# The turn from transform to mix in a spectral convolution kernel: another order of TensorE's column transforms, and products of 64 columns in place of 128

## What was changed

Four things are changed, all between the column transforms and fc.

1. Column transform 1 goes, as transform 0 did, by two products of 64 stationary columns for each image instead of one of 128.
2. Column transform 3 is called half by half: its first half after mix 0, its second between the halves of mix 2. `mix` is called for one half at a time and waits for that half's operand alone.
3. VectorE's list is written in another order: `copy_mixed` calls stand between the operands.
4. The last half mix, (3, 1), goes into two banks: nl 0 to 3 into slot0, nl 4 to 7 into aggp. Each has its own count on `mix_done`; VectorE copies the first, ScalarE the second, and fc waits for the second only ahead of its third group. SyncE's second 16 transfers of x wait for `mix_done` 9 in place of 8.

```diff
-        def mixed_part(ml, xx):
+        def mixed_part(ml, xx, nls=slice(0, 8)):
-            ps = slot[slot_of["mix", ml]][:, 512 * xx:512 * xx + 512]
-            return mixed[:, :, :, 4 * xx + ml, :], ps.rearrange("p (nl b g) -> p nl b g", nl=8, b=B)
+            ps = slot[slot_of["mix", ml]][:, 512 * xx:512 * xx + 512] if nls.start == 0 else aggp[:]
+            return mixed[:, nls, :, 4 * xx + ml, :], ps.rearrange("p (nl b g) -> p nl b g", nl=8, b=B)[:, nls]
...
-                    sp.wait_ge(mix_done, 6 if b == 0 else 8)
+                    sp.wait_ge(mix_done, 6 if b == 0 else 9)
...
             act.wait_ge(mix_done, 7)
             act.activation(*mixed_part(3, 0), ACT.Copy).then_inc(mixed_ready, 1)
+            act.wait_ge(mix_done, 9)
+            act.activation(*mixed_part(3, 1, slice(4, 8)), ACT.Copy).then_inc(mixed_ready, 1)
...
-            for n in range(8):
+            for n in range(6):
                 operand(n)
...
+            copy_mixed(0, 0)
+            copy_mixed(0, 1)
+            operand(6)
+            copy_mixed(1, 0)
+            copy_mixed(1, 1)
+            copy_mixed(2, 0)
...
+            operand(7)
+            copy_mixed(2, 1)
...
-            copy_mixed(3, 1)
+            copy_mixed(3, 1, slice(0, 4))
...
-                    if k:
+                    if k >= 2:
                         last = pe.matmul(ps[:, col:col + 64], y_rows[:, b, f:f + 4, :].rearrange("w g c -> w (g c)"),
                                          const("fwd_w")[:, 0:64], start=True, stop=True)
...
-            def mix(ml):
+            def mix(ml, xx):
+                ps = slot[slot_of["mix", ml]]
+                if xx == 0:
+                    take_slot(pe, ("mix", ml))
+                    pe.wait_ge(modes_in[ml], 64)
+                pe.wait_ge(bd_ready, 2 * ml + xx + 1)
+                pe.wait_ge(bd_act, 2 * ml + xx + 1)
+                for nl in range(8):
+                    to, col = (aggp, 64 * nl) if (ml, xx) == (3, 1) and nl >= 4 else (ps, 512 * xx + 64 * nl)
...
+                    if (ml, xx, nl) == (3, 1, 3):
+                        last.then_inc(mix_done, 1)
+                last.then_inc(mix_done, 1)
...
             f2(2)
-            mix(0)
-            f2(3)
-            for ml in range(1, 4):
-                mix(ml)
+            mix(0, 0)
+            mix(0, 1)
+            f2(3, 0)
+            mix(1, 0)
+            mix(1, 1)
+            mix(2, 0)
+            f2(3, 1)
+            mix(2, 1)
+            mix(3, 0)
+            mix(3, 1)
...
+                if k == 2:
+                    pe.wait_ge(mixed_ready, 2)
                 fc(k)
```

More of the change, by code:

```diff
@@ L662, in operand, with copy_mixed @@
                 ins.then_inc(bd_ready, 1)
+            def copy_mixed(ml, xx, nls=slice(0, 8)):
+                v.wait_ge(mix_done, 2 * ml + xx + 1)
+                nc.vector.tensor_copy(*mixed_part(ml, xx, nls)).then_inc(mixed_dve, 1)
             v.wait_ge(bd_zero, 2)
-            for n in range(8):
+            for n in range(6):
                 operand(n)
[L668 to L674, removed]
+            copy_mixed(0, 0)
[4 more added lines that the diff above has]
+            copy_mixed(2, 0)
             v.wait_ge(cst_in, 16)
@@ L907, in f2_part, with f2 @@
                     last.then_inc(f2_done, 1)
-            def f2(k):
+            def f2(k, *halves):
                 if k == 2:
                     take_slot(pe, ("f2", k))
-                for xx in range(2):
+                for xx in halves or (0, 1):
                     if k == 3:
@@ L922, in pair @@
                 f2_part(k, 1, s)
-            def mix(ml):
[L927 to L938, removed]
+            def mix(ml, xx):
[7 more added lines that the diff above has]
+                    to, col = (aggp, 64 * nl) if (ml, xx) == (3, 1) and nl >= 4 else (ps, 512 * xx + 64 * nl)
+                    for nq in range(4):
+                        n = 8 * nq + nl
+                        last = pe.matmul(to[32 * nq:32 * nq + 32, col:col + 64], modes[:, ml, n, 32 * xx:32 * xx + 32],
+                                         bd[ml][:, :, xx, n].rearrange("p g b r -> p b g r"), start=True, stop=True)
+                    if (ml, xx, nl) == (3, 1, 3):
+                        last.then_inc(mix_done, 1)
+                last.then_inc(mix_done, 1)
             def fc(k):
```

## The program it belongs to

```
x = x + L0(gn(x));  x = x + L1(gn(x))          # gn: per image and channel, mean 0, variance 1

L0: x_ft = rfftn(x); blk = einsum('bimn,hiomn->bhomn', x_ft[:, :, :32, :32], weight)
    xr = irfftn(blk in an otherwise empty spectrum)
    out = einsum('bchw,oc->bohw', xr, fc_w) + fc_b
L1: pooled = x.mean(h, w); att = softmax(sigmoid(pooled @ ksm_w.T))
    kernels = clip(real(ifft2(einsum('bk,koihw->boihw', att, dft_weight))))   # one 3x3 kernel set per image
    out = (conv3x3(x, kernels) + bias) * fbm_scale
```

## Where the time went without the edit

| | |
|---|---|
| median of 3 executions | 139.88 us (139.41 to 140.42) |
| the profiled execution | 140.62 us, of which span 138.8 us |
| TensorE, multiplies (PE) | 122.7 us busy, 88% |
| TensorE, weight loads (PEld) | 93.4 us, 67% |
| VectorE (DVE) | 88.0 us, 63% |
| ScalarE (ACT) | 70.7 us, 51% |
| GpSimd (POOL) | 52.6 us, 38% |
| granted TensorE clock, mean | 0.995 of full speed |
| chain that ended last, by engine | PE 80%, issue 6%, DVE 5%, DMA 3%, ACT 2% |

### Profiler output for the unedited kernel

The page is one execution under the profiler, slowest core; times in us unless marked ns, Lnnn a source line. Parts: engine busy times, 40 slices in busy tenths (PEclk is TensorE's granted clock), DMA queues, the critical chain, the costliest instruction groups (busy, mean ns, idle before and its releaser), DMA issues.

```text
span 138.8 us, 4752 instructions
## 1 busy us (share of the span) xinstructions
PE 122.7 (88%) x2028; PEld 93.4 (67%) x2028; DVE 88.0 (63%) x201; ACT 70.7 (51%) x142; POOL 52.6 (38%) x44
## 2 busy tenths in 40 slices
PE   0689997999998659979999979998999999999970
PEld 0679997899998549979999969883322423233440
DVE  0078687889969823633358675999882889922440
ACT  0487557548977014523317866654998429411100
POOL 7992000009969999999600460040500000000000
PEclk9999999999999999999999999999999999999998
DMA  3999988999900067688682899988989988773577
GB/s 87 261 226 236 248 191 280 310 378 401 340 9 7 5 152 174 144 189 190 153 191 47 169 175 171 202 202 171 201 173 173 200 185 180 171 156 86 115 157 146
DMA packets 71892, 25.17 MB, mean 181 GB/s; under 512 B 67904, under 2 KB 68160, under 8 KB 71872
## 3 DMA queue, kind: packets, MB, share of 16 engines
q1 hardware_dynamic: 70784, 24.62, 76.6%
q10 hardware_dynamic: 1088, 0.26, 0.9%
HBM read 14.38 MB, written 4.19 MB: 134 GB/s over the span
## 4 chain that ended last, share of the span: by engine, by line
PE 80%; issue 6%; DVE 5%; DMA 3%; ACT 2%; SPq 1%; DVEq 0%; ACTq 0%
PE slot L1043 27%; PE slot L956 10%; PE slot L877 10%; PE slot L971 8%; PE slot L899 5%; PE slot L936 5%; PE slot L945 5%; PE aggp L1001 3%; DMA x_buf<-x 3%; PE slot L903 2%; PE aggp L899 1%; PE small L899 1%; ACT L459 1%; DVE row_sq L611 1%; ACT q_buf L459 1%
## 5 line engine op out<-in xcount | busy, mean ns | idle before, releaser
L1043 PE MATMUL slot<-w_buf,conv_w 128*32 128x512 f32 (+1 forms) x136 | 31.8, 602 | 0.0
L1043 PE MATMUL slot<-y_buf,conv_w 128*32 128x512 f32 (+1 forms) x136 | 31.7, 602 | 0.0
L877 PE MATMUL slot<-cst,x_buf 128*64 128x64 f32 x512 | 18.2, 234 | 5.9 <-DMA x_buf<-x 4.6
L877 PEld LDWEIGHTS slot<-cst,x_buf 128*64 128x64 f32 x512 | 17.5, 148 | 6.3 <-issue 6.2
L816 DVE TENSOR_TENSOR bd_buf<-slot,q_buf 128x512 f32<-128x512 f32 (+1 forms) x17 | 11.1, 672 | 9.3 <-PE slot L1043 8.9
L441 POOL TENSOR_TENSOR x_buf<-y_buf 128x1024 f32<-128x1024 f32 x4 | 7.7, 1940 | 23.1 <-DVE y_buf L704 23.1
L971 PE MATMUL slot<-cst,t_buf 128*128 128x128 f32 x128 | 15.5, 278 | 0.8 <-issue 0.8
L971 PEld LDWEIGHTS slot<-cst,t_buf 128*128 128x128 f32 x128 | 14.7, 192 | 1.4 <-issue 1.2
L1043 PEld LDWEIGHTS slot<-y_buf,conv_w 128*32 128x32 f32 x136 | 8.8, 109 | 9.9 <-issue 9.6
L956 PE MATMUL slot<-cst,r_buf 128*64 128x128 f32 x256 | 14.6, 274 | 0.7 <-ACT r_buf L489 0.7
L611 DVE TENSOR_REDUCE row_sq<-q_buf 128x16 f32<-128x1024 f32 (+1 forms) x9 | 9.8, 1098 | 8.4 <-ACT q_buf L459 8.1
(11 more groups left out here) (125 smaller groups left out, 222.5 us busy)
## 6 DMA issues: line engine op xcount, KB each, us to landing
x_buf<-x SPq DMA_DIRECT2D x16, 256.0 KB, 4.4
w_buf<-w_modes SPq DMA_DIRECT2D x16, 256.0 KB, 5.4
x_buf<-x SPq DMA_DIRECT2D x32, 128.0 KB, 3.1
w_buf<-y_buf SPq DMA_DIRECT2D x16, 256.0 KB, 5.5
out<-bd_buf SPq DMA_DIRECT2D x28, 128.0 KB, 2.8
t_buf<-dft_w SPq DMA_DIRECT2D x4, 288.0 KB, 6.5
t_buf<-x_buf SPq DMA_DIRECT2D x8, 128.0 KB, 3.1
r_buf<-x_buf SPq DMA_DIRECT2D x8, 128.0 KB, 3.7
```

Source lines behind the costliest of these rows:

```text
L877: last = pe.matmul(ps[64 * ri:64 * ri + 64, col:col + 64], x_part(k)[:, i, q, :], const("fwd_h")[:, 64 * ri:64 * ri + 64], start=True, sto ...
L1043: last = pe.matmul(ps[32 * j:32 * j + 32, 32 * u0:32 * u1], cw[r][:, b, k, :], src, start=(k == terms[0][0]), stop=(k == terms[-1][0]))
```

## Measured

The kernel now needs 1.0% less time.

In 20 executions each, the changed kernel has a median of 139.42 us (137.49 to 141.34), the kernel before 140.18 us (139.10 to 144.31). The ratio is 0.9895 with a 95% interval of 0.9861 to 0.9930: faster by 1.05%, about 1.5 us, where 137.9 against 139.88 us (1.4%) was forecast. This ratio is taken only from executions within 1.5% of each kernel's fastest, 10 of the 20 of the changed kernel and 18 of the 20 of the kernel before; by the medians of all 20 the gain is 0.76 us, 0.5%. The profiled execution of the changed kernel took 139.57 us, its span is 137.8 us, 1.0 less than before.

What follows compares the result with a forecast made beforehand. TensorE's chain bounds it, with waits for 256-instruction blocks. Columns gain 1.5 us, block waits lose 0.7, the wait before fc gains 1.15: 1.95; forecast 139.88 - 1.94 = 137.9 us, range 136.0 to 139.7.

Steps and rivals of the forecast that it cites:

- Index 1 by 64 columns: Column transform 1: 2.16 us instead of 3.65, taking 1.49 us off TensorE; mix 0 starts at 34.43, not 35.9.
- 1218: TensorE instruction after which a 256-instruction block begins, in column transform 1; placed at 28.8 us, no wait reckoned.
- 1730: Block edge after this TensorE instruction, 9 products into mix 1: reached at 38.75 us, block there at 39.25.
- 1986: Block edge after this TensorE instruction, 8 products into mix 2: reached at 41.4 us, wait of 1.3 until 42.65.
- 2242: Block edge after this TensorE instruction, after mix 2: reached at 46.35 us, block there since 46.05, no wait.
- 2498: Block edge after this TensorE instruction, in mix 3's last product: 48.5 us by the work, block at 50.25.
- The cuts in sum: TensorE's waits for blocks ahead of fc: 2.8 us before, 0.5 + 1.25 + 1.75 = 3.5 after, 0.7 lost.
- The waits added: Mix 3's second half waits for operand 7, ready at 47.35 us, wanted at 47.4; all covered by TensorE.
- The copy in two banks: Between last half mix and fc: VectorE's half copy done by 49.05 us at most, removing the whole 1.01 us wait.
- Rival 1: Mixes to fc: no block waits, operands bound; fc 4.7 us earlier, 135.2 us in all; chance 0.12.
- Rival 2: From 28.8 us to fc: five blocks at one slow pace, deciding at 4.69 us each; 140.2 us at 4.74; chance 0.13.
- Rival 3: Behind fc: reload of x or row shifts set the pace, only 1.1 us gain left, 138.8 us; chance 0.12.

Runs made afterwards that it cites:

- the two runs with a block less: 56 of mix 1's 64 products left out, in the changed kernel (ratio to the kernel before 0.9776) and in the kernel before (0.9857).
- first pair by 128: Changed kernel with transform 0's first two images in products of 128 columns, 16 instructions fewer; ratio to the kernel before 0.9894.
- two pairs by 128: Changed kernel with transform 0's first four images by 128 columns and VectorE's bias products behind its last copy; ratios to the kernel before 0.9855 and 0.9885.

## Afterwards

### Why the prediction was right

It was right in direction, and the mechanism was the one it named: the block of 256 instructions as the clock of this stage. Of the 1.94 us forecast, 1.08 came in the profile (fc at 51.16 for 52.24), about 1.5 by the ratio and 0.76 by the medians. By its own steps:

- **Index 1 by 64 columns.** TensorE's work fell as reckoned, 64 records where 32 were, but mix 0 started at 35.78 and not at 34.43. The step that failed is 1218: the prediction put it at 28.8 without a wait and gave no reason ("1474 ... so no wait", the step after it, held). The block at 1218 came 6.6 us after TensorE had gone on at 23.55, against the 4.7 that I took as the upper bound. In the kernel before there was no cut, so that this block came within about 5.7 us. Eight of the 14 profiles have a cut here, of 0.24 to 1.26 us, with blocks of about 5.7 to 6.7 us, six have none, all under the weights' load (0.99 busy from 0 to 30 us in the changed kernel). The packets tell where the time went: in the changed kernel this block's packet took 0.96 us, like others, but began 4.2 us after TensorE had gone on, in the kernel before 3.1 us. What held it back is not shown. With this cut mix 0 began 1.35 us late; from there to fc it went in 15.4 us in place of 15.9, since the later blocks came sooner than forecast. So fc at 51.16 for 50.3 is two errors that partly cancel, and that the time still came out inside the range is in part luck.
- **1730:** 0.5 us forecast, none in the profile. By the work it was reached at 40.2, 3.8 us after 1474.
- **1986:** 1.25 forecast, 0.85 measured, in the right place; the block took 3.1 us, below the 3.4 that was taken as the lower bound.
- **2242:** none, as forecast.
- **2498, the last product of mix 3:** 1.75 forecast, 1.15 measured, in the right record; block 3.7 us, forecast 3.9.
- **The cuts in sum:** 3.5 us forecast; 3.2 idle in the records (1.22, 0.85, 1.15), with other terms in it.
- **The waits added** cost nothing, but only just: VectorE's part of operand 7 ended at 48.26, 2.02 us after its start as forecast, ScalarE's at 48.34, and mix 3's second half began at about 48.5, by its records. **The copy in two banks** took the whole 1.0 us off here; alone it left 0.27.
- **Behind fc** nothing changed: 86.5 to 86.7 us in every profile.

Rival 1 (no block waits) fell with the cuts themselves; its time is not out of reach, but the two runs with a block less show that the operand chain and VectorE's copies then hold TensorE. Rival 2 (slower by the block's pace) named the right danger with the right place to look: the block at 1218 took 6.6 us. But from 28.8 to 50.93 the mean over five blocks is 4.4 us, below its 4.69 (its time at 4.74 adds up to 140.1, not 140.2). Rival 3 (given back behind) fell: with the reload 2.3 us later still, nothing moved.

One expectation of mine behind the prediction was wrong in a way that matters. "The cuts eat half of what the columns give" made me expect the changed kernel without the columns to be 1 us faster. It was 0.9943 (0.9904 to 0.9981) against the changed kernel's 0.9895, slower by 0.5% if anything, with intervals that overlap; by the medians of all executions it is the changed kernel's equal, or faster by 1.0 us in the session that has both. So whether the columns are worth anything beside the other parts is not shown.

The page "Runtime: NRT & Kernel Launch" of the Trainium skill, section "Instruction fetch mechanics", holds with its blocks of 256 instructions and 16 KB: the cuts lie such blocks apart, and each ends after a packet. Its "mostly hidden" does not hold for a stretch that uses up a block in 2.15 us (0.85 and 1.15 us idle in the mixes), nor do the 2048 instructions that it gives TensorE show here, since the block that each cut waited for had landed only 1.2 to 1.7 us before TensorE went on.

### What to carry to other kernels

Where small products run back to back, count TensorE's instructions (here 4 for a float32 product, 1 for up to two waits that stand alone) and look whether unexplained gaps of "issue" lie 256 apart: then the bound is how fast instructions arrive, a product saved counts four instructions and a product split in two costs four more. Put slow work between the fast runs so that each block holds some, keep a block's edge out of the product that the next stage waits for, and expect a saving to uncover the next engine's queue at once. And where the executions of two kernels scatter differently, look at all of them before you rank the two: here the ratio and the medians do not rank the variants alike.

### What the runs showed of the hardware that I had not expected

The time for a block differs from one execution to the next: with idle DMA engines, between 38 and 46 us, the profiles have values from 2.9 (columns alone) over 3.1 (changed) and 3.9 (first pair by 128) to 4.4 us (two pairs by 128, first profile), and under the weight loads up to 6.7. The packets themselves took 0.9 to 1.9 us, and TensorE went on 1.2 to 1.7 us behind their end; the rest, 0.2 to 4.5 us, lies ahead of them. That this makes the executions of one kernel spread (137.5 to 141.3 us for the changed one) is likely, but no run isolates it.

The granted clock: none of the 12 executions of the two banks alone had a mean clock under 0.99, 2 of 12 and 1 of 12 of the other two kernels with transform 1 by 128 columns, but 6 of 12 with the columns alone, and 5 of 26 of the changed kernel in its two sets; of 74 executions of the kernel before, measured beside the experiments, 2 had. Those of the columns alone took 140.1 to 141.8 us, the others 137.5 to 139.4. What sets it off is not shown; in the two profiles that have it (the changed kernel again and the two pairs by 128) it follows a cut of 1.75 and 1.98 us in mix 2.

A wait that is already met is not free on TensorE: 64 instructions of two waits each put off its first product from 4.45 to 9.70 us.
